# Weight pieces settled by DVE some steps behind ACT's reading, with a ring of eight pieces and their loads on SyncE's queue

### Which function is being tuned?

```python
# layer 0; x is 16 x 2048 x 1024, two sequences on each core
x = x + layernorm(scan_mixer(layernorm(x)))   # linear recurrence along the sequence, plus a skip matmul
x = x + layernorm(bit_ffn(layernorm(x)))      # both weights ternary, 1024 -> 4096 -> 1024
# layer 1
x = x + layernorm(bit_attention(layernorm(x)))
x = x + layernorm(low_rank_ffn(layernorm(x)))

def weight_quant(w):
    scale = 1.0 / clip(mean(abs(w)), 1e-05)
    return clip(round(w * scale), -1, 1) / scale
```

### What does the change do?

Each step is split into read (ACT) and settle (the two DVE operations and the reload of the ring's slot), and a pass settles step j - lag ahead of reading step j: lag is 3 in the scan stage and 1 in the other three streams. The scan stage's ring grows from four to eight pieces; the room comes from a scratch tile of constants, whose work moves into the tiles tt. The loads of the two FFN streams move from ACT's queue to SyncE's, where the attention weights' loads already were.

```diff
-    brow = sb(stk, nc, "a_brow", [1, 4, 1024], F32)
+    more = [sb(stk, nc, "a_wst%d" % i, [128, 1024], F32) for i in range(4)]
...
-            for buf in (st_in, st_out) for i in range(2)]
+            for buf in (st_in, st_out) for i in range(2)] + [b[:] for b in more]
+    ring_free = [t_wi, t_wi, t_wt, t_wt] + [None] * 4
...
-    stream = fw.run(steps, ring, [t_wi, t_wi, t_wt, t_wt], [b[:] for b in rt],
-                    [b[:] for b in scr], t_wk, "scalar")
+    stream = fw.run(steps, ring, ring_free, [b[:] for b in rt],
+                    [b[:] for b in scr], t_wk, 3)
...
-    def run(self, steps, ring, ring_free, rt, scr, out_free, queue="sync"):
+    def run(self, steps, ring, ring_free, rt, scr, out_free, lag):
...
-            load[j] = p.copy(queue, "%s_w%d" % (self.pref, j % R), ring[j % R], self.src[w][n],
+            load[j] = p.copy("sync", "%s_w%d" % (self.pref, j % R), ring[j % R], self.src[w][n],
                              after=[emptied[j - R] if j >= R else ring_free[j % R]])
-        for j in range(min(R, len(steps))):
-            fetch(j)
-        for j, (kind, w, n) in enumerate(steps):
-            st = ring[j % R]
+        def read(j):
+            kind, w, n = steps[j]
+            st, sl = ring[j % R], j % 2
             if kind == "sum":
...
+                read_t[j] = scr_t[sl] = p.op("scalar", lambda E: E.activation(
+                    scr[sl], st, AF.Abs, accum_out=self.acc[w][:, n:n + 1]),
                     after=[load[j], scr_t[sl]] + out_free)
-                self.parts[w].append(emptied[j])
+                self.parts[w].append(read_t[j])
             else:
-                t = p.op("scalar", lambda E, st=st, w=w: E.activation(
+                read_t[j] = p.op("scalar", lambda E: E.activation(
                     st, st, AF.Identity, bias=self.com.cround[:],
                     scale=self.rscale[:, w:w + 1]), after=[load[j], self.rs_t[w]])
...
+        def settle(j):
+            kind, w, n = steps[j]
+            st, r = ring[j % R], n % 2
+            emptied[j] = read_t[j]
+            if kind == "round":
+                emptied[j] = t = p.op("vector", lambda E: E.tensor_scalar(
+                    rt[r], st, -ROUND, 1.0, ALU.add, ALU.min),
+                    after=[read_t[j], rt_free[r]] + out_free)
+                rt_free[r] = self.done[w][n] = p.op("vector", lambda E: E.tensor_scalar(
+                    self.dst[w][n], rt[r], -1.0, None, ALU.max, saturate=False),
                     after=[t] + out_free)
             if j + R < len(steps):
                 fetch(j + R)
+
+        for j in range(min(R, len(steps))):
+            fetch(j)
+        for j in range(len(steps) + lag):
+            if j >= lag:
+                settle(j - lag)
+            if j < len(steps):
+                read(j)
             yield
...
+            if (k, i) in ((1, 0), (NWIN + 1, 0)):
+                next(stream, None)
```

More of the change, by code:

```diff
@@ L253, in build_l0_attn @@
     for dst, src in ((normw[:], dram["norm_w"][:]), (b_in[:], dram["b_in"][:]),
-                     (brow[0:1, 0, :], dram["b_out"][:]), (brow[0:1, 1, :], dram["b_skip"][:]),
+                     (tt[0][0:1, :], dram["b_out"][:]), (tt[1][0:1, :], dram["b_skip"][:]),
                      (dec_c[:, 0:2], dram["log_decay"][:])):
@@ L273, in build_l0_attn @@
     t = p.op("gpsimd", lambda E: E.tensor_tensor(
-        brow[0:1, 0, :], brow[0:1, 0, :], brow[0:1, 1, :], ALU.add), after=[t_cin])
+        tt[0][0:1, :], tt[0][0:1, :], tt[1][0:1, :], ALU.add), after=[t_cin])
     for j, row in enumerate((0, 32, 64)):
         t = p.op("gpsimd", lambda E, row=row: E.tensor_copy(
-            b3[row:row + 1, :], brow[0:1, 0, :]), after=[t, t_m])
+            b3[row:row + 1, :], tt[0][0:1, :]), after=[t, t_m])
         if j < 2:
             t = p.op("gpsimd", lambda E, row=row: E.tensor_copy(
-                brow[0:1, 2, :], b3[row:row + 1, :]), after=[t])
+                tt[2][0:1, :], b3[row:row + 1, :]), after=[t])
             t = p.op("gpsimd", lambda E: E.tensor_tensor(
-                brow[0:1, 0, :], brow[0:1, 0, :], brow[0:1, 2, :], ALU.subtract), after=[t])
+                tt[0][0:1, :], tt[0][0:1, :], tt[2][0:1, :], ALU.subtract), after=[t])
     t_b3 = t
@@ L507, in __init__ @@
         self.rs_t, self.done = [None] * nw, [{} for _ in range(nw)]
-    def run(self, steps, ring, ring_free, rt, scr, out_free, queue="sync"):
+    def run(self, steps, ring, ring_free, rt, scr, out_free, lag):
         p, R = self.p, len(ring)
-        load, emptied, rt_free, scr_t = {}, {}, [None, None], [None, None]
+        load, read_t, emptied, rt_free, scr_t = {}, {}, {}, [None, None], [None, None]
         def fetch(j):
             _, w, n = steps[j]
-            load[j] = p.copy(queue, "%s_w%d" % (self.pref, j % R), ring[j % R], self.src[w][n],
+            load[j] = p.copy("sync", "%s_w%d" % (self.pref, j % R), ring[j % R], self.src[w][n],
@@ L527, in run @@
                     after=[load[j], scr_t[sl]] + out_free)
-                self.parts[w].append(emptied[j])
+                self.parts[w].append(read_t[j])
             else:
-                t = p.op("scalar", lambda E, st=st, w=w: E.activation(
+                read_t[j] = p.op("scalar", lambda E: E.activation(
                     st, st, AF.Identity, bias=self.com.cround[:],
                     scale=self.rscale[:, w:w + 1]), after=[load[j], self.rs_t[w]])
-                r = n % 2
-                emptied[j] = t = p.op("vector", lambda E, st=st, r=r: E.tensor_scalar(
-                    rt[r], st, -ROUND, 1.0, ALU.add, ALU.min), after=[t, rt_free[r]] + out_free)
@@ L536, in run @@
-                rt_free[r] = self.done[w][n] = p.op(
-                    "vector", lambda E, r=r, w=w, n=n: E.tensor_scalar(
-                        self.dst[w][n], rt[r], -1.0, None, ALU.max, saturate=False),
+        def settle(j):
[8 more added lines that the diff above has]
+                    self.dst[w][n], rt[r], -1.0, None, ALU.max, saturate=False),
@@ L792, in silu @@
             after=[conv_t[(k, i)], down_t.get((k - 2, 3, i // 4)),
-                   fw.done[1][31] if b else None])
+                   fw.done[1][31] if k == 1 else None])
         if i % 4 == 0 and k:
@@ L927, in ffn_windows @@
     rt = [spare[:, 2 * 1024 * 6 + 1024 * i:2 * 1024 * 6 + 1024 * (i + 1)] for i in range(2)]
-    stream = fw.run([("round", 1, n) for n in range(32)], ring, [None] * 6, rt, None, [],
-                    "scalar")
+    stream = fw.run([("round", 1, n) for n in range(32)], ring, [None] * 6, rt, None, [], 1)
     fetch_residual(0)
@@ L989, in ffn_windows @@
                                     [z_t[NT - 4 + n] for n in range(4)] + [up_end[k - 1]] * 2,
-                                    None, scr, [q_t[NT - 1], xT_t[NT - 1]])
+                                    None, scr, [q_t[NT - 1], xT_t[NT - 1]], 1)
                 next(stream, None)
@@ L1000, in ffn_windows @@
                                     [aw.parts[3][n] for n in (6, 7, 2, 3, 4, 5)] + [up_end[k - 1]] * 2,
-                                    scr, None, [up_end[k - 1], aw.parts[3][6], aw.parts[3][7]])
+                                    scr, None, [up_end[k - 1], aw.parts[3][6], aw.parts[3][7]], 1)
                 next(stream, None)
```

### What does the profiler show before the change?

One profiled execution on the slowest core, in us unless ns is written; L12 is line 12 of the kernel. 1 busy time (PEld: TensorE's weight loads), 2 busy tenths in 40 slices (PEclk: granted clock), 3 DMA queues, 4 the chain that ended last, 5 costly groups with the idle time before them and its releaser, 6 DMA issues.

```text
span 2909.5 us, 34254 instructions; the slowest of 8 cores (2891.4 to 2909.5 us)
## 1 busy us (share of the span) xinstructions
PE 2149.2 (74%) x11460; PEld 1012.8 (35%) x11460; DVE 1916.0 (66%) x3275; ACT 1626.4 (56%) x2462; POOL 1193.5 (41%) x1431
## 2 busy tenths in 40 slices
PE   2565543456989889989889761888889748888886
PEld 1222221122434344444333320345545414333332
DVE  3445554689888878888867772577777645666653
ACT  2554443355646555565558550477777736666664
POOL 4333333302554646465545442222221044555544
PEclk9777766688999999999999885999999769999998
DMA  5765554331101111111035443344443392232111
GB/s 171 219 209 181 181 181 138 133 123 44 59 30 59 37 58 37 58 51 37 29 123 177 160 141 102 64 92 99 101 96 74 87 231 87 73 108 92 69 44 72
DMA packets 155703, 300.29 MB, mean 103 GB/s; under 512 B 77534, under 2 KB 83678, under 8 KB 155532
## 3 DMA queue, kind: packets, MB, share of 16 engines
q1 hardware_dynamic: 128312, 219.44, 24.7%
q10 hardware_dynamic: 21236, 73.42, 8.0%
q0 software_dynamic: 5984, 5.24, 1.3%
HBM read 227.29 MB, written 75.50 MB: 104 GB/s over the span
## 4 chain that ended last, share of the span: by engine, by line
PE 32%; DVE 30%; POOL 13%; ACT 12%; issue 6%; DMA 5%; SPq 1%; ACTq 0%; POOLq 0%
PE c_psH L767 8%; PE b_psP L1189 5%; PE c_psO L879 5%; DVE c_cv L782 3%; DVE c_cv L779 3%; POOL b_xs L1118 2%; PE f_psO L1446 2%; DMA a_xs<-x 2%; DVE c_w L537 2%; POOL a_xs L404 2%; PE b_psP L1210 2%; ACT c_cv L773 2%; PE f_psH L1534 1%; PE f_psQ L1547 1%; DVE c_mxb L811 1%
## 5 line engine op out<-in xcount | busy, mean ns | idle before, releaser
L767 PE MATMUL c_psH<-c_xqT,c_w 128*128 128x512 bf16 x2048 | 529.8, 406 | 130.8 <-DVE c_cv L782 129.7
L767 PEld LDWEIGHTS c_psH<-c_xqT,c_w 128*128 128x128 fp8e4 x2048 | 203.6, 102 | 402.9 <-issue 208.8
L779 DVE SCALAR_TENSOR_TENSOR c_cv<-c_psH,c_cw,c_cv 128x510 f32<-128x510 f32 x256 | 189.1, 739 | 158.1 <-ACT c_cv L773 157.3
L773 ACT ACTIVATE c_cv<-c_psH,c_cw 128x512 f32<-128x512 f32 x256 | 174.4, 681 | 204.1 <-PE c_psH L767 202.8
L879 PE MATMUL c_psO<-c_w,c_h2b 128*128 128x512 fp8e4 x1024 | 251.6, 394 | 24.1 <-DVE c_h2b L869 24.1
L879 PE MATMUL c_psO<-c_w,c_h2a 128*128 128x512 fp8e4 x1024 | 246.5, 385 | 0.0
L1250 ACT ACTIVATE b_pr<-b_psS,b_nb,b_scl 128x128 bf16<-128x128 f32 x512 | 192.5, 465 | 92.6 <-DVE b_nb L1246 91.9
L1189 PE MATMUL b_psP<-b_xqT,c_w 128*128 128x512 bf16 x1024 | 235.6, 384 | 4.8 <-DVE b_qg L1200 3.1
L1539 ACT ACTIVATE f_hs<-f_psH,f_b 128x512 bf16<-128x512 f32 x256 | 168.1, 684 | 116.9 <-PE f_psH L1534 116.8
L1118 POOL TENSOR_SCALAR b_xs<-b_xs,b_mv 128x1024 f32<-128x1024 f32 x32 | 91.0, 2844 | 320.6 <-DVE b_mv L1116 315.8
L862 ACT ACTIVATE c_ur<-c_uf,cmagic 128x512 f16<-128x512 f32 x256 | 180.2, 712 | 41.4 <-POOL c_uf L854 22.5
(11 more groups left out here) (284 smaller groups left out, 4564.9 us busy)
## 6 DMA issues: line engine op xcount, KB each, us to landing
a_stout<-c_w1t ACTq DMA_DIRECT2D x33, 512.0 KB, 4.4
a_xs<-x SPq DMA_DIRECT2D x32, 512.0 KB, 4.7
x<-a_xs SPq DMA_DIRECT2D x32, 512.0 KB, 2.9
c_xs<-x SPq DMA_DIRECT2D x32, 512.0 KB, 3.3
c_xr<-x SPq DMA_DIRECT2D x32, 512.0 KB, 3.4
c_h2b<-c_w2t ACTq DMA_DIRECT2D x32, 512.0 KB, 3.4
x<-c_xr SPq DMA_DIRECT2D x32, 512.0 KB, 2.6
b_xs<-x SPq DMA_DIRECT2D x8, 2048.0 KB, 10.5
```

What stands on the lines that cost most here:

```text
L767: t = p.op("tensor", lambda E, c=c: E.matmul(h[:], w1[:, c, 128 * i:128 * (i + 1)], xqT[b][:, c, :], start=(c == 0), stop=(c == 7)), after ...
L773: conv_t[(k, i)] = p.op("scalar", lambda E: E.activation(a[:], h[:], AF.Identity, scale=cw[:, 1, i:i + 1]), after=[t, t_const, silu_t.get( ...
L779: t = p.op("vector", lambda E: E.scalar_tensor_tensor(a[:, 1:511], h[:, 0:510], cw[:, 0, i:i + 1], a[:, 1:511], ALU.mult, ALU.add), after= ...
```

### How long did it take before?

| | us |
|---|---|
| time, median of 3 runs | 2912.54 (2910.97 to 3065.39) |
| the profiled execution | 2911.17 |
| span of its slowest core | 2909.5 |
| PE busy | 2149.2 |
| DVE busy | 1916.0 |
| ACT busy | 1626.4 |
| POOL busy | 1193.5 |

### What did the forecast say?

The prediction took the order of work inside one pass, with DVE waiting for ACT's reading, as the scan stage's bound. It summed 2912.5 - 44 - 12 = 2856, gave part back to x loads, and said 2860 us, range 2820 to 2900.

### Did it help?

Faster: a run takes 3.5% less time than it did.

The changed kernel takes 2810.76 us (lowest 2809.25) against 2912.18 us of the kernel before on the same chip: 0.9651 of it, 95% interval 0.9632 to 0.967, so 101.4 us less. In some executions of every kernel here the cores of one die ran at a lower granted clock than the rest, which lifts single times and some medians; the ratios leave the clearest of these out, and where a median is lifted the lowest time stands beside it.

The account below looks back on a forecast made before the run.

Parts of the forecast that it names:

- The mechanism: Scan stage, rounding: DVE's wait for ACT's reading, 61.5 and 59.3 us idle, lies on the loop that sets the pace.
- the main term: Rounding stretch, some 18 tiles or 4.5 groups of four, reaches the summing pace: 4.5 x 9.8 = 44 us gained.
- what leaves ACT's order: Loads, with their waits for DVE, are taken out of ACT's order; stated without a time of its own.
- the x loads: Summing stretch: DVE waits 37.1 us for x; the deeper ring on one queue counted as nothing for these loads.
- The FFN window: First FFN window: DVE waits 29.3 us for ACT's reading; 40% of it taken as gain, 12 us.
- the attention weights' rounding: Rounding of the attention weights: gain counted as zero.
- The other side: Weight loads precede x loads in SyncE's queue, x 3 us later over 32 tiles: about 3010 us; slower by over 2%: 0.05.
- The range: Whole kernel: 2820 to 2900 us around a forecast of 2860 us.
- a gain of over 2%: Whole kernel: faster by over 2% given chance 0.42, against 0.53 for within 2%.

### Why was the prediction right in kind and too small in size?

The main cause of the 101.4 us is the lag of three steps in the scan stage. With that alone put back to 0 the kernel took 2868.3 us against 2810.76 us, so it carries 57 us. DVE runs in order; at lag 0 it stood for 96.8 us in 28 waits in front of rounding pieces that ACT had not read yet, with the statistics and the join of the tile behind it, and with the lag these waits are gone. About 46 of the 57 us are these waits, and about 12 come from the later place that the lag gives to the weight pieces' reloads. Of the rest, 22 to 25 us come from the stream in the first FFN window (its lag and queue put back: 2835.38 us), and the remainder, about 20 us, from moving the scan stage's weight loads off ACT's order. The ring of eight carries nothing that the times show: with lag 3 and four pieces the two fastest executions took 2809.49 and 2810.98 us.

Below, the summing stretch is the scan stage up to the first rounding, and the rounding stretch goes on from there to the FFN's first up-projection.

- **The mechanism was right.** The prediction named DVE's in-order wait for ACT's reading as the thing on the loop that sets the pace. A run in which DVE settled right behind ACT's reading again, with the reloads left in their new place, shows it by itself: 97.0 us of waiting and a rounding stretch of 298.2 us, against none and 251.9 us after the change. The wait alone is worth 46 us.

- **The step that failed: the main term was mis-sized, 44 us predicted, 66 measured.** The prediction let the rounding stretch fall to the summing pace of before, 49.3 us for four tiles, and no further, for everything that the change does there. Over 16 tiles the pace became 44.7 us, from 58.5. The 49.3 us was no floor: in the summing stretch it was set in part by x loads that landed late, and the change speeds that stretch up too (44.1 us). The 66 us are 46 for DVE's wait and 20 for the loads that left ACT's order. That 44 lies near the 46 of the wait alone is luck, since the 44 came from the wrong floor and was meant to hold both.

- **No term stood for what leaves ACT's order.** This is the 20 us just named. The prediction said that the loads, with their waits for DVE, leave ACT, and then gave it no time of its own. With the queue as the only change left in the scan stage, the rounding stretch went from 318.2 to 298.3 us. ACT had waited 22.9 us for DVE's settling there (19.0 + 1.5 + 1.2 + 1.2), and a load's issue took it 0.33 us. With the lag in place the queue is worth less, some 10 us (2822.66 us with the loads put back on ACT's queue, lowest 2818.36), since ACT then no longer waits for the settling.

- **Nothing was counted for the x loads, and the summing stretch lost 12.6 us.** That the ring and the queue do nothing for them was right at lag 0: the first rounding came at 212.4 us with eight pieces and at 210.4 with four, against 212.7 before. What was missed is that the lag shifts the reloads also: at lag 0 the weight loads were issued behind ACT's reads, shortly ahead of the next store and x load; with the lag they go out right behind the previous x load, most of a pass ahead of the next one. With only the reloads' place moved, DVE still at lag 0, the first rounding came at 200.3 us, and x landed in 4.2 us at the median and 6.7 at most, against 5.3 and 9.6.

- **The FFN window was mis-sized by half: 12 us predicted, 24 measured.** Only DVE's 29.3 us of waiting were taken, and 40% of them, since DVE was busy for most of the window. The waits ran both ways: ACT also stood 33.2 us for DVE's settling, and with that window's stream put back alone both came back, 33.1 us on ACT and 27.1 on DVE. Without the two DVE went from 82 to 92% busy in the window.

- **Nothing for the attention weights' rounding was right:** from the first down-projection to the end the kernel took 2185.6 us before and 2186.9 after.

- **The other side did not come.** Weight loads queued ahead of x loads were feared to make each x land 3 us later, a figure worked out from no measurement. In the summing stretch the median fell from 5.3 to 4.4 us and the maximum from 10.1 to 6.3, since the weight loads stand behind the x load of the pass before.

- **The range was too narrow for its own gaps:** it ended at 2820 us, 9 us above the time, and a gain of over 2% had been given 0.42. Three terms of 12 to 20 us each (the x loads, ACT's order, the other half of the FFN window) were set to nothing or halved, all in the same direction.

Not settled: how much of the FFN window's 24 us is lag and how much queue, which were put back together; whether a lag shorter than three steps would do in the scan stage; and what the granted clock gave. It rose from 0.74 to 0.82 in the rounding stretch, where the mean skip matmul went from 450 to 410 ns, as TensorE's idle time before the skip's first matmul fell from 52.6 to 21.9 us; this came with the shorter waits and was not tried by itself.

### What carries over to other kernels?

When two in-order engines hand pieces to each other beside the main work, let the second take the pieces of the pass before: the wait costs everything behind it, not only its own step. A lag also moves the reloads that follow it; look where they fall among the loads that the main loop waits for. Before spending memory on a deeper ring, try the lag on the old one, and do not take a stretch of the same kernel as a floor unless the change leaves what bounds it alone.

### What did the runs show of the hardware that was not expected?

Now that DVE settles pieces without waiting, it does so while GpSimd ends the tile, and the two slow each other. In order of time (start us, us, engine, line), after the change:

```profile
251.53 0.69 DVE L540 TENSOR_SCALAR c_w<-a_rt 128x1024 fp8e4<-128x1024 bf16 x1
...
251.66 1.20 POOL L392 TENSOR_TENSOR a_po<-a_po,expo 128x1 f32<-128x1 f32 x1
```

```profile
399.52 2.34 POOL L404 TENSOR_TENSOR a_xs<-a_tt,a_xs 128x1024 f32<-128x1024 f32 x1
399.55 2.87 DVE L540 TENSOR_SCALAR c_w<-a_rt 128x1024 fp8e4<-128x1024 bf16 x1
```

GpSimd's power over one column of 128x1 takes 0.57 us in the mean before the change; begun 0.13 us behind DVE's 0.69 us operation it takes 1.20 us, about the rest of DVE's and its own. The other way round, DVE's operation takes 2.87 us, the 2.31 us that GpSimd's addition still ran and 0.56 more. The Trainium skill, "SBUF — State Buffer", section "Who interferes with whom", says that a DVE instruction in a two-port mode and GpSimd contend for a shared pair of ports: the one that issues first has it for its whole instruction and the other is fully blocked. Both rows agree; that these DVE operations ran in such a mode no run shows directly. In the rounding stretch the three small operations that end a tile on GpSimd rose from 0.22 + 0.57 + 0.41 = 1.20 us to 0.48 + 1.00 + 0.65 = 2.13 us in the mean (1.21 us with the scan stage's lag put back to 0 alone), and ACT's rescaling waits for them (43.5 us before, 61.1 after). That is an estimate of 0.9 us a pass given back by the change; whether it lies on the loop was not tried.
